# Attention probabilities turned by four transposing transfers a head in place of TensorE transposes

## The chip, the cores and the metric

The kernel runs on one core of a Trainium2 chip. The metric is the device time of one execution in microseconds. The names are those of the profile: PE is TensorE (PEld its weight loads), DVE is VectorE, ACT is ScalarE, POOL is GpSimd, SP is SyncE, which only issues transfers here.

## The reference

One layer of a vision-language model on x of 8 batches x 256 tokens x 256 features, with a context of 8 x 1601 keys x 128 features:

```
xn = layernorm(x)
q = rmsnorm((xn @ Wq), gq)          # 16 heads of 128
k = rmsnorm((ctx @ Wk), gk);  v = ctx @ Wv
attn = softmax(q k^T / sqrt(128))   # 256 queries x 1601 keys, per batch and head
x = x + tanh(g_xattn) * ((attn v) @ Wo)
y = layernorm(x)                    # then a mixture of 8 experts, top 1, and a shared expert
x = x + tanh(g_ffn) * (shared(y) + routed(y))
```

There are 8 x 16 = 128 pairs of batch and head; they are called heads below. The change touches only what lies between the exponentials and the product of the probabilities with the context, and what had to give way to it.

## The kernel before, in words

Every product that needs more than 16 bits is done as three fp16 products (`splits3`, lines 281 to 283): an operand is held as a high half (its fp16 value) and a low half (what is left, again in fp16). Wk is folded into the queries (`qp_hi`, `qp_lo`) and Wv with Wo into one matrix a head (`vo_hi`, `vo_lo`), so that a head works on the context itself.

A run has a setup, eight batches, and the experts. A batch has three stages. Keys: 13 tiles of keys give the squares of the keys (PE, ACT line 927, DVE line 1149), from which the inverse norms come. Queries: 16 heads of q, its sums of squares, and `qp`. Then the 16 heads.

A head has these steps, all with lines of the code printed below:

- `score` (PE): two tiles of 128 queries, four chunks of 400 or 401 keys each, 8 score steps of 3 matmuls into three rotating PSUM banks.
- `scaled` (DVE, line 1258): each score chunk times the keys' inverse norms (`rk_bcast`, loaded for each head by SP, line 352), written as fp32 to `sp`, with its maximum; `bias` (lines 1273, 1276) makes the exponential's bias of a query tile.
- `exps` (ACT, line 974): one exponential over 128 x 1601 for each query tile, in place, with its sum.
- `tr` (PE, line 692): fp32 transposes of the exponentials, 128 x 128 each, 26 a head in seven groups (two key tiles by two query tiles in a group, the last group one key tile), into three rotating PSUM banks.
- `p_hi` (ACT, line 982) and `p_rest` (DVE, line 1283): the high and low half of each group, out of PSUM.
- `pv` (PE): for each of the 13 key tiles three matmuls of 256 columns into one PSUM bank.
- `ot_hi`, `ot_rest`, `vo`, `add_head`: the head's output is split, multiplied with `vo`, and added to `x_all`.

The order of the work on PE, ACT and DVE within a head is written out by hand in `PE_STEPS`, `ACT_STEPS` and `DVE_STEPS` (lines 95 to 97). A letter is a step: C is `tr`, D is `pv`, S and N are score chunks of the next head and of the one after, V is `vo` of the head before; H is `p_hi`, X `exps` of the next head; L is `p_rest`, T and N are `scaled`, M is `bias`, A `add_head`, O the split of the output. The scores of the next head are thus made between the transposes and products of this one. `PE_LAST` and its like hold the order of a batch's last head, in which the context of the next batch is transposed (P).

SP issues, for each head, one broadcast load of the keys' inverse norms (800.5 KB), once a batch the context. POOL does the Newton steps of the inverse norms and then splits the experts' weights of 6 chunks a batch in DRAM, each chunk a load, two instructions and a store. In the setup the tokens of all eight batches are normalized, transposed and split (lines 1123 to 1133, 541, 912) before the first keys.

Of the kernel before, what the change touches and what calls it, by code (L numbers as in the profile page):

```python
# [23 lines left out]
F32 = mybir.dt.float32  # L24
# [35 lines left out]
def flamingo_layer(nc, x, ctx, g_xattn, g_ffn, Wq, Wk, Wv, Wo, gq, gk,  # L60
# [23 lines left out]
    SCORE_BANK = [0, 1, 2, 0, 1, 2, 0, 1]  # L84
# [22 lines left out]
    with top:  # L107
# [3 lines left out]
        def sb(name, shape, dt, stack=top):  # L111
# [5 lines left out]
        zeros = sb("zeros", [P, DM], F32)  # L117
# [7 lines left out]
        lnr = sb("lnr", [P, 3, NT], F32)  # L125
        one_col = sb("one_col", [P, 2 * HG - 1], F32)
# [7 lines left out]
        rs_rows = sb("rs_rows", [HG, SQ], F32)  # L134

# [7 lines left out]
        xnt_hi = sb("xnt_hi", [P, B, KT * SQ], F16, att)  # L143
        xnt_lo = sb("xnt_lo", [P, B, KT * SQ], F16, att)
# [19 lines left out]
        rkt = sb("rkt", [H, KV], F32, att)
        rq = sb("rq", [P, QT, H], F32, att)
        nrq = sb("nrq", [P, QT, H], F32, att)
        mx4 = sb("mx4", [P, QT, 4], F32, att)
        mx = sb("mx", [P, QT], F32, att)
        nbias = sb("nbias", [P, QT], F32, att)
        psum_p = sb("psum_p", [P, 2, QT], F32, att)  # L170
        rden = sb("rden", [P, QT], F32, att)
        ot_hi = sb("ot_hi", [P, SQ], F16, att)
        ot_lo = sb("ot_lo", [P, SQ], F16, att)
        att.close()
# [9 lines left out]
        xn2 = sb("xn2", [P, NT, DM], F32, ffn)  # L184
        ys_in = sb("ys_in", [P, NT, DM], F32, ffn)
# [10 lines left out]
        rwt_hi = sb("rwt_hi", [P, KT, E], F16, ffn)  # L196
        rwt_lo = sb("rwt_lo", [P, KT, E], F16, ffn)
# [26 lines left out]
        S_BANK, T_BANK, O_BANK, V_BANK = bank[0:3], bank[3:6], bank[6], bank[7]  # L224
# [19 lines left out]
        s_sc, s_scd, s_nb, s_exp, s_tr, s_hi, s_lo, s_pv, s_oh, s_ol, s_vo, s_acc = map(sem, (  # L244
            "score_ps", "score_used", "bias_ready", "exp_done", "pt_ps", "pt_hi_done",
            "pt_lo_done", "pv_done", "ot_hi_done", "ot_lo_done", "vo_done", "head_added"))
# [13 lines left out]
        paced_dve, paced_pe, paced_pool = sem("paced_dve"), sem("paced_pe"), sem("paced_pool")  # L260
# [24 lines left out]
        def group_parts(g):  # L285

            if 2 * g + 1 < FT:
                return [(P, slice(0, 2))]
            return [(KROWS[2 * g + i], slice(i, i + 1)) for i in range(2) if 2 * g + i < NKT]

# [22 lines left out]
        CONSTS = 12  # L313

        @block.sync
        def _(sp):
# [29 lines left out]
            with sp.Fori(0, NS) as j:  # L346
                sp.dma_start(xs_dram[ds(j * P, P), :], zeros[:, :]).then_inc(f_zero, 16)
# [57 lines left out]
        def _(pool):  # L405
# [12 lines left out]
            pool.memset(zeros[:, :], 0.0).then_inc(c_done, 1)  # L418
# [7 lines left out]
            n = 10  # L426
# [12 lines left out]
            flat = xn[:, :, :].rearrange("p t m -> p (t m)")  # L439
            w_f = flat[:, 0:CHUNK]  # L440
            w_16 = flat[:, CHUNK:2 * CHUNK].bitcast(F16).rearrange("p (s c) -> p s c", s=2)
            assert E % B == 0 and KT * F2 % CHUNK == 0 and CHUNK % DM == 0

            def split_weights(e, gate, up, down_w, n):
                for c in range(CHUNKS):
                    k, half = c // 2, c % 2
                    if c < 2 * KT:
                        src = (up if half else gate)[..., k * P:(k + 1) * P, :]
                        dst = w_f
                        if len(src.shape) == 3:  # L450
                            src = src.rearrange("a p f -> p (a f)")
                    else:
                        f = (c - 2 * KT) * (CHUNK // DM)
                        rows = down_w[..., f * P:f * P + CHUNK // DM * P, :]
                        dst = w_f.rearrange("p (f m) -> p f m", m=DM)
                        src = (rows.rearrange("a (f p) m -> p (a f) m", p=P) if len(rows.shape) == 3 else
                               rows.rearrange("(f p) m -> p f m", p=P))
                    pool.dma_start(dst, src).then_inc(w_loaded, 16)
                    pool.wait_ge(w_loaded, (n + c + 1) * 16)
                    pool.sem_inc(paced_pool, 1)  # L460
                    pool.tensor_copy(w_16[:, 0, :], w_f).then_inc(w_chain, 1)
                    pool.wait_ge(w_chain, (n + c) * 2 + 1)
                    pool.tensor_tensor(w_16[:, 1, :], w_f, w_16[:, 0, :], ALU.subtract).then_inc(w_chain, 1)
                    pool.wait_ge(w_chain, (n + c) * 2 + 2)
                    pool.dma_start(w16_dram[ds(e * P, P), :].rearrange("p (s c) -> p s c", s=2)[
                        :, :, c * CHUNK:(c + 1) * CHUNK], w_16).then_inc(w_stored, 16)
                    pool.wait_ge(w_stored, (n + c + 1) * 16)


            with pool.Fori(0, B) as b:  # L470
# [16 lines left out]
                for i in range(E // B):  # L487
                    e = b * (E // B) + i
                    w = gate_up[ds(e, 1)]
                    split_weights(e, w[:, :, 0:FF], w[:, :, FF:F2], down[ds(e, 1)], e * CHUNKS)  # L490
            split_weights(E, sh_gate, sh_up, sh_down, B * (E // B) * CHUNKS)
# [16 lines left out]
        def _(pe):  # L508
# [26 lines left out]
            for b in range(B):  # L535
                if b >= 2:
                    pe.wait_ge(xt_lo_s, b - 1)
                pe.wait_ge(xn_ready, b * QT + QT)
                for k in range(KT):
                    for t in range(QT):  # L540
                        m = pe.transpose(bank[5 + 2 * (b % 2)][:, k * SQ + t * P:k * SQ + (t + 1) * P],
                                         xn[:, (b * QT + t) % 4, k * P:(k + 1) * P], ident[:, :])
                m.then_inc(xt_ps, 1)
            pe.wait_ge(c_done, CONSTS)
            pe.wait_ge(vo_s, H // 2)
            pe.wait_ge(xt_lo_s, B)
            pe.wait_ge(w_split, 6)

            def ctx_t(b, c):
# [3 lines left out]
                elif c == 3:  # L553
                    pe.wait_ge(tp_lo, b * 4 + 1)
                for t in range(4 * c, min(4 * c + 4, NKT)):
                    r = KROWS[t]
                    m = pe.transpose(bank[c % 3][:, (t - 4 * c) * P:(t - 4 * c) * P + r], ctx_f[0:r, t, :],  # L557
# [12 lines left out]
            def keys(b, last_head=None):  # L570
# [3 lines left out]
                if last_head is not None:  # L574
                    last_head()
                with pe.Fori(1, FT) as t:
# [26 lines left out]
            def batch(b, last=False):  # L603

                def q_mm(h, u):
                    pe.wait_ge(q_lo_s, b * H + h + 1)
                    for k in range(KT):
# [3 lines left out]
                                    (xnt_hi[:, ds(b, 1), cols], xnt_lo[:, ds(b, 1), cols]),  # L611
# [36 lines left out]

                for u in range(2):
# [3 lines left out]
                pe.wait_ge(s_ol, b * H + 1)  # L653
# [18 lines left out]
                def score(h, k):  # L672
                    n8 = (b * H + h) * 8
                    t, (c0, cn) = k // 4, CH[k % 4]
                    last = {0: -2, 1: -1, 2: -3}.get(k, k - 3)
                    pe.wait_ge(s_scd, n8 + last + 17)
                    q0 = (qp_hi[:, ds(h, 1), t * P:(t + 1) * P], qp_lo[:, ds(h, 1), t * P:(t + 1) * P])
                    splits3(pe, S_BANK[SCORE_BANK[k]][:, 0:cn], q0,
# [849 lines left out]
```

## Time and profile before

| | us |
|---|---|
| median of 3 runs | 2493.09 (2491.74 to 2494.9) |
| the profiled execution, its own time | 2493.76 |
| its span, first to last instruction | 2492.2 |

| engine | busy us | share of the span | instructions |
|---|---|---|---|
| PE | 2328.5 | 93% | 16437 |
| DVE | 1912.6 | 77% | 5246 |
| ACT | 1475.9 | 59% | 2608 |
| POOL | 324.0 | 13% | 590 |

The profiled execution's own time is longer than its span by 1.6 us. A mean duration of a matmul is longer than what it adds to the engine's time, since matmuls overlap; what each adds is read in the chain of waits. One batch takes some 276 us of the span, the heads of it some 204.

### The profile page before, as it was taken

The numbers are of one execution on the slowest core, as the hardware profiler recorded it, in microseconds if no ns is written. First come the engines' busy times: TensorE is split into PE (matmuls) and PEld (weight loads), VectorE is DVE, ScalarE is ACT, GpSimd is POOL, SyncE is SP. The second block draws the span as 40 slices with busy tenths as digits, with TensorE's granted clock in tenths as the row PEclk, the third lists the DMA queues.
The fourth block names the chain that finished last, engine by engine and source line by source line (L and its number), as shares of the span: only waits on it lengthen the run. The fifth ranks groups of instructions, "written<-read, shape, count | busy, mean of one in ns | idle before, by whom it ended". The sixth has DMA issues, their size and how long they took to land.

```text
span 2492.2 us, 59203 instructions
## 1 busy us (share of the span) xinstructions
PE 2328.5 (93%) x16437; PEld 1592.9 (64%) x16437; DVE 1912.6 (77%) x5246; ACT 1475.9 (59%) x2608; POOL 324.0 (13%) x590
## 2 busy tenths in 40 slices
PE   4999999999999999999999999999999998999897
PEld 3467755776477756776477756776577756776564
DVE  6778886888788887888788877888688788886433
ACT  3755575556655575556655675557655674555332
POOL 2130003100230013100220013000220012300202
PEclk6999999999999999999999999999999999999998
DMA  5041103210131103210131104210221002324212
GB/s 197 24 132 70 53 1 102 89 61 27 43 117 66 53 1 111 87 66 14 60 113 66 40 1 133 79 65 1 82 104 57 36 24 99 126 90 170 101 56 79
DMA packets 61463, 180.29 MB, mean 72 GB/s; under 512 B 6912, under 2 KB 34704, under 8 KB 60176
## 3 DMA queue, kind: packets, MB, share of 16 engines
q1 hardware_dynamic: 51152, 146.01, 16.6%
q0 software_dynamic: 10176, 32.51, 4.0%
q8 instruction: 80, 1.31, 0.2%
q14 instruction: 55, 0.45, 0.1%
HBM read 153.30 MB, written 25.20 MB: 72 GB/s over the span
## 4 chain that ended last, share of the span: by engine, by line
PE 78%; ACT 8%; issue 7%; DVE 5%; ACTq 1%; DMA 1%; SPq 0%; DVEq 0%
PE bank L281 21%; PE bank L282 19%; PE bank L283 19%; PE bank L692 15%; ACT sp L974 5%; PE bank L620 2%; DVE pt_lo L1283 1%; ACT pt_hi L982 1%; PE bank L646 1%; DVE sp L1258 1%; DMA qp_lo<-in_L_xattn_Wo_dram 1%; DVE ht_lo L1451 1%; PE bank L813 0%; DVE xn L1128 0%; PE bank L557 0%
## 5 line engine op out<-in xcount | busy, mean ns | idle before, releaser
L982 ACT ACTIVATE pt_hi<-bank 128x512 f16<-128x512 f32 (+1 forms) x896 | 505.6, 564 | 633.4 <-PE bank L692 633.0
L1283 DVE TENSOR_TENSOR pt_lo<-bank,pt_hi 128x512 f16<-128x512 f32 (+1 forms) x896 | 580.3, 648 | 171.8 <-ACT pt_hi L982 171.1
L1258 DVE CUSTOM_DVE_ANT_0 sp<-bank,rk_bcast 128x400 f32<-128x400 f32 (+1 forms) x1024 | 563.2, 569 | 37.1 <-PE bank L283 34.8
L692 PE MATMUL bank<-ident,sp 128*128 128x128 f32 (+1 forms) x3328 | 516.4, 275 | 42.2 <-ACT sp L974 42.2
L281 PE MATMUL bank<-pt_hi,ctx_hi 128*128 128x256 f16 (+1 forms) x1664 | 455.5, 274 | 29.2 <-DVE pt_lo L1283 21.9
L974 ACT ACTIVATE sp<-sp,nbias,rq 128x1601 f32<-128x1601 f32 x256 | 438.7, 1714 | 51.6 <-DVE nbias L1276 51.6
L692 PEld LDWEIGHTS bank<-ident,sp 128*128 128x128 f32 (+1 forms) x3328 | 388.2, 141 | 111.7 <-issue 89.1
L283 PE MATMUL bank<-pt_hi,ctx_lo 128*128 128x256 f16 (+1 forms) x1664 | 453.3, 272 | 0.0
L282 PE MATMUL bank<-pt_lo,ctx_hi 128*128 128x256 f16 (+1 forms) x1664 | 453.1, 272 | 0.0
L281 PE MATMUL bank<-ctxt_hi,qp_hi 128*128 128x400 f16 (+1 forms) x1024 | 343.6, 336 | 12.0 <-DVE mx L1258 6.1
L283 PE MATMUL bank<-ctxt_hi,qp_lo 128*128 128x400 f16 (+1 forms) x1024 | 341.7, 334 | 0.0
L282 PE MATMUL bank<-ctxt_lo,qp_hi 128*128 128x400 f16 (+1 forms) x1024 | 341.5, 333 | 0.0
L1149 DVE TENSOR_REDUCE ssk<-k_sq 128x512 f32 (+2 forms) x416 | 269.1, 685 | 4.7 <-ACT k_sq L927 4.6
L927 ACT ACTIVATE k_sq<-bank 128x512 f32<-128x512 f32 (+1 forms) x416 | 248.3, 597 | 31.2 <-PE bank L283 11.0
L281 PEld LDWEIGHTS bank<-pt_hi,ctx_hi 128*128 128x128 f16 (+1 forms) x1664 | 161.3, 97 | 148.7 <-DVE pt_lo L1283 101.8
L308 POOL TENSOR_TENSOR ssc<-ssc 128x208 f32<-128x208 f32 x24 | 12.7, 530 | 1340.7 <-DVE ssc L303 1337.8
L282 PEld LDWEIGHTS bank<-pt_lo,ctx_hi 128*128 128x128 f16 (+1 forms) x1664 | 162.8, 98 | 20.3
L283 PEld LDWEIGHTS bank<-pt_hi,ctx_lo 128*128 128x128 f16 (+1 forms) x1664 | 162.4, 98 | 19.4
L281 PE MATMUL bank<-wk_hi,ctxt_hi 128*128 128x512 f16 (+1 forms) x416 | 158.5, 381 | 1.5 <-DVE ctxt_lo L1140 1.5
L283 PE MATMUL bank<-wk_hi,ctxt_lo 128*128 128x512 f16 (+1 forms) x416 | 158.4, 381 | 0.0
L282 PE MATMUL bank<-wk_lo,ctxt_hi 128*128 128x512 f16 (+1 forms) x416 | 158.4, 381 | 0.0
L283 PEld LDWEIGHTS bank<-ctxt_hi,qp_lo 128*128 (+1 forms) x1024 | 99.7, 97 | 75.5 <-issue 1.1
(223 smaller groups left out, 3138.1 us busy)
## 6 DMA issues: line engine op xcount, KB each, us to landing
rk_bcast<-keys_inverse_norms SPq DMA_DIRECT2D x128, 800.5 KB, 4.2
split_weights<-xn POOLq DMA_DIRECT2D x54, 256.0 KB, 2.5
w<-split_weights SPq DMA_DIRECT2D x8, 1536.0 KB, 16.1
xn<-_L_ffn_gate_up_proj_dram POOLq DMA_DIRECT2D x32, 256.0 KB, 2.9
ctx_f<-in_ctx_dram SPq DMA_DIRECT2D x8, 768.0 KB
xn<-in_L_ffn_down_proj_dram POOLq DMA_DIRECT2D x16, 256.0 KB, 3.2
sorted_tokens<-zeros SPq DMA_DIRECT2D x23, 128.0 KB, 2.1
xs_in<-sorted_tokens SPq DMA_DIRECT2D x23, 128.0 KB, 2.0
```

The source lines that it names most:

```text
L281: pe.matmul(ps, lhs[0], rhs[0], start=start, stop=False)
L282: pe.matmul(ps, lhs[0], rhs[1], start=False, stop=False)
L283: return pe.matmul(ps, lhs[1], rhs[0], start=False, stop=stop)
L620: pe.matmul(bank[6][0:HG, 0:SQ], one_col[:, HG - 1 - h % HG:2 * HG - 1 - h % HG], q_sq[:, h % 4, :], start=(h % HG == 0), stop=(h % HG == ...
L646: m = pe.transpose(bank[7][0:H, o:o + r], ssc[0:r, 1, t * H:(t + 1) * H], ident[0:r, 0:r])
L692: m = pe.transpose(T_BANK[g % 3][0:r, s * SQ + q * P:s * SQ + (q + 1) * P], SP[u][q][:, t * P:t * P + r], ident[:, :])
L927: act.activation(k_sq[0:r, g, :], bank[g][0:r, :], ACT.Square).then_inc(kn_sq, 1)
L974: act.activation(SP[u][q][:, :], SP[u][q][:, :], ACT.Exp, bias=nbias[:, q:q + 1], scale=rq[:, q, ds(h, 1)], accum_out=psum_p[:, u, q:q + 1 ...
L982: m = act.activation(pt_hi[0:r, g, w, :], T_BANK[g % 3][0:r, :].rearrange("p (s q) -> p s q", s=2)[:, w, :], ACT.Copy)
L1149: dve.tensor_reduce(ssk[0:r, ds(t, 1), g * 4:(g + 1) * 4], k_sq[0:r, g, :].rearrange("p (h d) -> p h d", h=4), X, ALU.add).then_inc(kn_sum, 1)
L1258: dve.tensor_tensor_reduce(SP[u][q][:, c0:c0 + cn], S_BANK[SCORE_BANK[k]][:, 0:cn], RK[u][:, c0:c0 + cn], 1.0, NEG, ALU.mult, ALU.max, mx4 ...
L1283: m = dve.tensor_tensor(pt_lo[0:r, g, w, :], T_BANK[g % 3][0:r, :].rearrange("p (s q) -> p s q", s=2)[:, w, :], pt_hi[0:r, g, w, :], ALU.s ...
```

## The change

After the exponentials, ACT writes the high half of the probabilities in query rows (`pq_hi`, 128 x 1601 fp16, one copy for each query tile) and DVE the low half (`pq_lo`, one subtraction for each query tile; both inputs now lie in SBUF). SP then issues four transposing transfers a head, SBUF to SBUF, each 128 x 1664 fp16 (416 KB; 63 columns are zero padding): high and low half of either query tile, in the order hi 0, lo 0, hi 1, lo 1. They land in `pt_hi` and `pt_lo`, which are now double buffered by head. `pv` of a head waits until all four have landed. The PE transposes, their seven high and seven low pieces a head, and their three PSUM banks go; the scores get a fourth bank.

Around it: `ot_rest` and `add_head` of a head now come in the next head's steps; SP's order in a head is the load of the inverse norms for the head after the next, then the four transposing transfers; the last head's `pv` comes after the first key tile of the next batch; to make room in SBUF, the tokens of one batch only are held as fp16 halves and made one batch ahead, not all in the setup, and several buffers share memory. SP waits for the zeroing of a DRAM buffer before its loop.

The core of the diff:

```diff
-    PE_STEPS = "C0 S4 V C1 D0 C2 S5 S6 D1 C3 D2 C4 S7 D3 C5 D4 N0 N1 C6 D5 N2 D6 N3"
-    ACT_STEPS = "H0 H1 H2 X0 H3 H4 H5 H6 X1 O"
-    DVE_STEPS = "L0 M0 A L1 T4 L2 T5 T6 L3 L4 T7 M1 L5 N0 L6 N1 N2 N3 O"
+    PE_STEPS = "S4 S5 V S6 S7 D0 D1 D2 N0 D3 D4 D5 N1 D6 D7 D8 N2 D9 D10 D11 N3 D12"
+    DVE_STEPS = "T0 O T1 L T2 T3 M0 T4 A T5 T6 T7 M1 K"
+    PE_LAST = "V P0 P1 P2 P3 Q"
+    DVE_LAST = "O L A P0 P1 P2 P3 Q"
...
+            def transposes(b, h, u):
+                n = b * H + h
+                sp.wait_ge(s_pv, n + 1)
+                for q in range(QT):
+                    sp.wait_ge(s_hi, 2 * n + q + 1)
+                    sp.sem_inc(paced_sp, 1)
+                    sp.dma_start_transpose(pt_hi[:, u, q, :, :], pq_hi[q][:, :]).then_inc(pt_ld[u][q], 16)
+                    sp.wait_ge(s_lo1 if q else s_lo0, n + (3 if q else 1))
+                    sp.sem_inc(paced_sp, 1)
+                    sp.dma_start_transpose(pt_lo[:, u, q, :, :], pq_lo[q][:, :]).then_inc(pt_ld[u][q], 16)
...
-                with sp.Fori(1, H // 2) as j:
+                with sp.Fori(0, H // 2 - 1) as j:
                     for u in range(2):
-                        load_rk(b, 2 * j + u, u)
+                        load_rk(b, 2 * j + 2 + u, u)
+                        transposes(b, 2 * j + u, u)
+                for u in range(2):
+                    transposes(b, H - 2 + u, u)
...
-                def tr(h, u, g):
...
+                def pv(h, u, t):
                     n = b * H + h
-                    pe.wait_ge(s_lo, n * 7 + g + 8)
-                    if g == 0:
+                    if t == 0:
                         pe.wait_ge(s_ol, n + 1)
                         pe.wait_ge(rq_guess, 2 * b + 2)
+                        for q in range(QT):
+                            pe.wait_ge(pt_ld[u][q], 16 * (n - u) + 64)
+                        pe.sem_inc(paced_pe, 1)
+                    r = KROWS[t]
+                    m = splits3(pe, O_PS[u].rearrange("p (q c) -> p q c", q=QT), (ctx_hi[0:r, t, :], ctx_lo[0:r, t, :]),
+                                (pt_hi[0:r, u, :, t, :], pt_lo[0:r, u, :, t, :]), start=(t == 0), stop=(t == NKT - 1))
...
-                def p_hi(h, g):
+                def p_hi(h, u, q):
                     n = b * H + h
+                    act.wait_ge(pt_ld[1 - u][q], 16 * (n + u) + 32)
+                    act.wait_ge(s_exp, 2 * n + q + 3)
+                    act.activation(pq_hi[q][:, 0:KV], SP[u][q][:, :], ACT.Copy).then_inc(s_hi, 1)
...
-                def p_rest(h, g):
+                def p_lo0(h, u):
                     n = b * H + h
+                    dve.wait_ge(s_hi, 2 * n + 1)
+                    dve.tensor_tensor(pq_lo[0][:, 0:KV], SP[u][0][:, :], pq_hi[0][:, 0:KV], ALU.subtract).then_inc(s_lo0, 1)
+
+                def p_lo1(h, u):
+                    n = b * H + h
+                    dve.wait_ge(s_hi, 2 * n + 2)
+                    dve.tensor_tensor(pq_lo[1][:, 0:KV], SP[u][1][:, :], pq_hi[1][:, 0:KV], ALU.subtract).then_inc(s_lo1, 1)
```

In `DVE_STEPS` after, T is `scaled` of the next head (eight chunks), K and L are `p_lo0` of the next head and `p_lo1` of this one, O and A belong to the head before.

## Rows read from the trace of the kernel before

**Rows 1.** The page: busy time by engine, TensorE's clock over the span.
```profile
PE 2328.5 (93%) x16437; PEld 1592.9 (64%) x16437; DVE 1912.6 (77%) x5246; ACT 1475.9 (59%) x2608; POOL 324.0 (13%) x590
...
PEclk6999999999999999999999999999999999999998
```

**Rows 2.** Chain of waits: start us, us, what; an even head's second exponential, two batches.
```profile
158.24 1.18 ACT sp L974
...
183.81 1.18 ACT sp L974
...
434.51 1.18 ACT sp L974
```

**Rows 3.** Stretches: us, then busy us of each engine, granted clock, DMA share, GB/s.
```profile
158.24:311.24 153.00, 148.20 (x1142) 111.94 (x1140) 126.05 (x384) 90.28 (x145) 10.94 (x14) 1.00 0.21 75
```

**Rows 4.** Chain of waits in one head: transposes, then score and pv matmuls.
```profile
160.16 0.65 PE bank L692 x4
160.82 0.17 PE bank L281
...
161.32 0.11 PE bank L281
...
161.98 0.44 PE bank L692 x4
...
170.33 0.23 PE bank L692 x2
```

**Rows 5.** Groups by line in 158.24 to 311.24 us, 12 heads: busy us, mean ns.
```profile
L1283 DVE TENSOR_TENSOR pt_lo<-bank,pt_hi 128x512 f16<-128x512 f32 (+1 forms) x84 | 54.5, 648 | 16.0 <-ACT pt_hi L982 16.0
L1258 DVE CUSTOM_DVE_ANT_0 sp<-bank,rk_bcast 128x400 f32<-128x400 f32 x96 | 52.9, 568 | 3.2 <-PE bank L283 3.1
...
L982 ACT ACTIVATE pt_hi<-bank 128x512 f16<-128x512 f32 (+1 forms) x85 | 47.8, 562 | 64.0 <-PE bank L692 64.0
...
L974 ACT ACTIVATE sp<-sp,nbias,rq 128x1601 f32<-128x1601 f32 x24 | 41.1, 1713 | 0.0
...
L1303 DVE SCALAR_TENSOR_TENSOR x_all<-bank,rden,x_all 128x256 f32 x24 | 10.5, 479 | 0.7
...
L1276 DVE TENSOR_SCALAR nbias<-mx,nrq 128x1 f32<-128x1 f32 x24 | 5.1, 214 | 5.1 <-DVE mx L1273 4.8
...
L1273 DVE TENSOR_REDUCE mx<-mx 128x1 f32<-128x4 f32 x24 | 3.6, 152 | 1.5
```

**Rows 6.** Lines 1242 and 969, SBUF to fp16 in SBUF: duration ns min/median/max.
```profile
L1242 DVE TENSOR_TENSOR ctx_lo<-ctx_f,ctx_hi x24: 276/958/959, 118.2 to 2056.7; 128x768 f16<-128x768 f32 x16, 65x128 f16<-65x128 f32 x8
L969 ACT ACTIVATE ctx_hi<-ctx_f x24: 310/843/856, 117.3 to 2055.1; 128x768 f16<-128x768 f32 x16, 65x128 f16<-65x128 f32 x8
```

**Rows 7.** The page: queue (packets, MB, share) and issues (KB each, us to landing).
```profile
q1 hardware_dynamic: 51152, 146.01, 16.6%
...
rk_bcast<-keys_inverse_norms SPq DMA_DIRECT2D x128, 800.5 KB, 4.2
...
sorted_tokens<-zeros SPq DMA_DIRECT2D x23, 128.0 KB, 2.1
```

**Rows 8.** Stretches: the last 52 us, whose transfers move rows of 256 fp32 numbers.
```profile
2440.00:2492.00 52.00, 34.32 (x215) 20.82 (x213) 19.05 (x37) 9.46 (x18) 15.32 (x16) 0.87 0.29 89
```

**Rows 9.** Line 352, SP's issue of a load: duration ns min/median/max.
```profile
L352 SPq DMA_DIRECT2D rk_bcast<-keys_inverse_norms x128: 332/333/833, 119.7 to 2235.6; - x128
```

**Rows 10.** Instructions in order of time: a batch's head 0, last scaled, first pv.
```profile
408.05 0.58 DVE L1258 CUSTOM_DVE_ANT_0 sp<-bank,rk_bcast 128x400 f32<-128x400 f32 x1
...
413.35 0.28 PE L281 MATMUL bank<-pt_hi,ctx_hi 128*128 128x256 f16 x1 [0.53 <-DVE pt_lo L1283]
```

**Rows 11.** Instructions in order of time: setup's tokens, POOL's split of Wq, first context transposes.
```profile
37.30 8.53 POOL L435 TENSOR_TENSOR wq_lo<-sp,wq_hi 128x1024 f16<-128x1024 f32 x4 [23.98 <-ACT wq_hi L908]
39.63 1.11 PE L541 MATMUL bank<-ident,xn 128*128 128x128 f32 x4 [3.99 <-DVE xn L1128]
...
56.80 2.94 PE L557 MATMUL bank<-ident,ctx_f 128*128 128x128 f32 x13 [1.56 <-issue]
```

More of the change, by code:

```diff
@@ L425, in _ @@
             pool.memset(upto[:, :, :], 1.0).then_inc(c_done, 1)
-            n = 10
+            for t in range(QT):
+                pool.memset(pq_hi[t][:, KV:KPAD], 0.0).then_inc(c_done, 1)
+                pool.memset(pq_lo[t][:, KV:KPAD], 0.0).then_inc(c_done, 1)
+            n = 10 + 2 * QT
             pool.wait_ge(c_done, n)
@@ L436, in _ @@
                                    ).then_inc(w_split, 1)
[L439 to L467, printed above, removed]
@@ L470, in _, with load_weights @@
-            with pool.Fori(0, B) as b:
+            assert KT * F2 % CHUNK == 0 and CHUNK % DM == 0 and CHUNKS % 2 == 0 and 2 * CHUNKS <= H and E == B
+            def load_weights(gate, up, down_w, c, n):
+                k, half = c // 2, c % 2
+                if c < 2 * KT:
+                    src = (up if half else gate)[..., k * P:(k + 1) * P, :]
+                    dst = w_f[:, :]
+                    if len(src.shape) == 3:
+                        src = src.rearrange("a p f -> p (a f)")
+                else:
+                    f = (c - 2 * KT) * (CHUNK // DM)
+                    rows = down_w[..., f * P:f * P + CHUNK // DM * P, :]
+                    dst = w_f[:, :].rearrange("p (f m) -> p f m", m=DM)
+                    src = (rows.rearrange("a (f p) m -> p (a f) m", p=P) if len(rows.shape) == 3 else
+                           rows.rearrange("(f p) m -> p f m", p=P))
+                if not among_first(n, 1):
+                    pool.wait_ge(w_stored, n * 16)
+                pool.dma_start(dst, src).then_inc(w_loaded, 16)
@@ L471, in _, with batch @@
+            def batch(b, last=False):
                 chain = Chain(pool, pool_chain, b * POOL_STEPS, carrier=paced_pool)
@@ L486, in _ @@
                 assert chain.n == POOL_STEPS, chain.n
[L487 to L491, printed above, removed]
+                w = gate_up[ds(b, 1)]
+                parts = [(b, w[:, :, 0:FF], w[:, :, FF:F2], down[ds(b, 1)])]
+                if last:
+                    parts.append((E, sh_gate, sh_up, sh_down))
+                for i, (e, gate, up, down_w) in enumerate(parts):
+                    for c in range(CHUNKS):
+                        n = (b + i) * CHUNKS + c
+                        load_weights(gate, up, down_w, c, n)
+                        split_weights(e, c, n)
+            batch(0)
+            with pool.Fori(1, B - 1) as b:
+                batch(b)
+            batch(B - 1, last=True)
             pool.wait_ge(f_zero, 16 * NS)
@@ L909, in _, with tokens_hi @@
                                ).then_inc(w_hi_s, 1)
-            for b in range(B):
+            def tokens_hi(b):
                 act.wait_ge(xt_ps, b + 1)
-                act.activation(xnt_hi[:, b, :], bank[5 + 2 * (b % 2)][:, :], ACT.Copy).then_inc(xt_hi_s, 1)
+                act.activation(xnt_hi[:, :], bank[5][:, :], ACT.Copy).then_inc(xt_hi_s, 1)
+            tokens_hi(0)
             act.wait_ge(ld["small"], 64)
@@ L927, in squares @@
                         act.activation(k_sq[0:r, g, :], bank[g][0:r, :], ACT.Square).then_inc(kn_sq, 1)
-                with act.Fori(0, FT) as t:
+                squares(0, P)
+                if last_ot is not None:
+                    last_ot()
+                with act.Fori(1, FT) as t:
                     squares(t, P)
@@ L1010, in batch @@
                 head(H - 2, 0)
-                head(H - 1, 1, steps=ACT_END if last else ACT_LAST)
-                if not last:
-                    keys(b + 1)
+                for step in (ACT_END if last else ACT_LAST).split():
+                    kind, i = step[0], int(step[1:] or 0)
+                    if kind == "P":
+                        ctx_t_hi(b + 1, i)
+                    elif kind == "Q":
+                        tokens_hi(b + 1)
+                    elif kind == "G":
+                        token_hi(i, bank[i % 2])
+                if last:
+                    ot_hi_of(H - 1, 1)
+                else:
+                    keys(b + 1, lambda: ot_hi_of(H - 1, 1))
             with act.Fori(0, B - 1) as b:
@@ L1115, in _ @@
             dve.wait_ge(ln_aggr, NT)
-            v, y, w = (ssc[:, i, 0:NT] for i in range(3))
+            v, y, w = (lnx[:, i, :] for i in range(3))
             setup(dve.tensor_scalar(v, mv[:, :, 1], EPS, None, ALU.add))
@@ L1305, in add_head, with head @@
                     m.then_inc(s_acc, 1)
-                def head(h, u, more=True, add=True, steps=DVE_STEPS):
+                def head(h, u, add=True, steps=DVE_STEPS):
                     for step in steps.split():
@@ L1311, in head @@
                             scaled(h + 1, 1 - u, i)
-                        elif kind == "N" and more:
-                            scaled(h + 2, u, i)
                         elif kind == "M":
@@ L1332, in batch @@
                         bias(0, k // 4)
-                for k in range(AHEAD):
-                    scaled(1, 1, k)
+                p_lo0(0, 0)
+                if not last:
+                    dve.wait_ge(xt_ps, b + 1)
+                    tokens_norm(b + 1)
                 head(0, 0, add=False)
```

279 lines of the change are left out of this document (136 added, 143 removed).

## The prediction

> **What bounds the kernel now.** The page first: PE is busy 93% of the span at full clock, the next engine 77% [rows 1]. The chain of waits next, since a share over the span says nothing of a stage: the same exponential comes back every 25.57 us, so a head takes 12.78, and the next batch repeats it 276.3 us later [rows 2]. Sixteen heads are 204 us of these, eight batches of them 1636 of 2492 us, so the heads are where the change is worth anything. There PE is busy 148.2 of 153.0 us, DVE 126.05, ACT 90.3 [rows 3]: 12.35, 10.50 and 7.52 us of a head's 12.75. PE bounds, DVE is close behind, ACT has room.
>
> **What goes from PE.** What a matmul adds to the chain is 0.44 us for a group of four transposes, 0.23 for the last two, 0.17 for a score matmul and 0.11 for one of pv [rows 4]. Transposes: 6 x 0.44 + 0.23 = 2.87 us, and 0.2 more at the first group of each head (0.65), which waits for the exponential. What stays: 24 x 0.17 + 39 x 0.11 + 6 x 0.11 for vo = 9.0 us. PE could thus run a head in 9.0 us and the bound moves.
>
> **What DVE does then.** Out go seven low pieces, 54.5 / 12 = 4.54 us a head [rows 5]. In come two subtractions of 128 x 1601 with both inputs in SBUF. The nearest row has the same kinds: 958 ns for 768 elements, 276 for 128 [rows 6], 1.066 ns an element, so 958 + 833 x 1.066 = 1846 ns, 3.69 us for two. From the busy union: 10.50 - 4.54 + 3.69 = 9.65 us. That is the low end, since the old pieces overlapped their neighbours. The high end adds the durations that stay: scaled 52.9, add_head 10.5, nbias 5.1, max 3.6, and 17.3 more for the accumulator reads, the output's split and the denominators (what the view's smaller groups add up to), 89.4 / 12 = 7.45, with 3.69 makes 11.14, and the waits inside the chain of maximum and bias, (5.1 + 1.5) / 12 = 0.55 [rows 5], make 11.7. I take 10.9, between the two, as most of the overlap (scaled behind scaled) stays.
>
> **ACT.** Out go 47.8 / 12 = 3.98 us [rows 5], in come two copies of 1601 elements: 843 + 833 x 0.833 = 1.54 us by the row of line 969 [rows 6], at most the exponential's 1.71 [rows 5]. 7.52 - 3.98 + 3.1 (to 3.4) = 6.6 to 7.0 us. Hidden under DVE's 10.9; without that cover it would be the last of the engines to bound.
>
> **The transfers, which no row shows.** Each of the four moves 416 KB from SBUF to SBUF through a transposition. Low end, by bytes alone: between 128 KB (2.1 us to landing) and 800.5 KB (4.2) [rows 7] a KB costs 3.1 ns, so 1.3 us of the queue and 3.0 us to landing. Nearer, by pieces: a row of a 128-column block has 256 bytes, so a transfer is 1664 pieces, 104 for each of 16 engines. The last stretch moves 1 KB rows: 0.29 x 52 x 16 = 241 us of engine time for 89 x 52 = 4.63 MB, 53 ns a packet [rows 8]; the whole queue has 2854 bytes a packet and 0.166 x 2492 x 16 / 51152 = 129 ns [rows 7]. The line through both gives 21 ns for 256 bytes, 104 x 21 = 2.2 us. High end, if a piece costs as much as the queue's mean packet: 104 x 129 ns = 13.4 us. I take 2.2, between plain small packets and the bytes, as it lies nearest to the small-packet row; whether a transposition costs more than a plain copy of such pieces is the open point. The load of the inverse norms is 800.5 x 3.1 = 2.5 us a head. So the queue needs 4 x 2.2 + 2.5 = 11.3 us a head (7.7 at the low end). SP issues five transfers in place of one; at 0.33 us each [rows 9] 1.7 us, nothing; for a transposing one that price too is only a floor.
>
> The Trainium skill speaks of this on two pages that disagree. "DMA: Bandwidth & Descriptors", section "Latency and other measured facts", gives a transposing transfer 261 GB/s; an estimate from it is 1.6 us each, 9.0 us a head with the load, and DVE would stay the bound. "VectorE: DVE Perf Modes", section "The three transpose paths", gives one 128 x 128 block 1309 ns by DMA against 390 on TensorE; if blocks did not overlap, an estimate from it is 52 x 1.309 = 68 us a head. No row here shows either.
>
> **The new wait.** pv of a head waits for lo 1. In DVE's new order a head's time t0 is followed by T0, O, T1, L: 0.5 + 0.8 + 0.5 + 1.85 = 3.7 us. Landing by 2.1 - 0.4 + 2.2 = 3.9 us more, D0 can start at 7.6. Behind it on PE stands N0, the next-but-one head's first chunk, for which DVE waits at t0 plus a period: D0 to D2 and N0 are 9 x 0.11 + 3 x 0.17 = 1.5, ready at 9.1 against 10.9. Slack 1.8 us, so a landing of up to 5.7 us costs nothing and each us beyond lengthens every head by one. PE stands idle meanwhile, which costs nothing while the clock holds.
>
> **A head after:** DVE 10.9, the queue 11.3, both near; SP's order puts the big load ahead of hi 0 and part of it runs in gaps. I take 11.2.
>
> **Ends of a batch.** At its start pv of head 0 came 5.3 us after the last scaled chunk [rows 10]; now M1 0.6, the exponential 1.9, hi 1.6, lo 1.85 and a landing of 3.9 give 9.9. DVE goes on with head 1 meanwhile, so only part shows. At its end the last pv stands behind one key tile. Together I take 3 us a batch lost (0 to 8).
>
> **Setup.** The tokens of eight batches hold the chain until the context transposes at 56.8 us. With one batch they would be done at some 43 us, but POOL's split of Wq ends at 37.3 + 8.5 = 45.8, and the context transposes also wait for it [rows 11]. They start at about 48: 9 us saved. The tokens of later batches, 0.8 + 0.7 on DVE and 1.1 on PE, go into the batch ends above.
>
> **Sum.** 16 x (12.78 - 11.2) = 25.3 us a batch, less 3, is 22.3; eight are 178; with 9, 187. The profiled execution took 2493.8 us, 0.7 over the median: 2493.8 - 187 - 0.7 = 2306 us.
>
> **Rivals.**
> 1. *The queue is the bound and the kernel is slower.* Mechanism: the four transpositions run one behind another at t us each, on the engines or at their issue on SP, and a head takes 4 t + 2.5. From t = 2.6 us on that is more than 12.78. At t = 4 a head takes 18.5: 2493 + 128 x 5.7 = 3220 us; at t = 4.7 it is 3560. For it: no row prices a transposition, the high end is 13.4, and t need only exceed my value by a fifth. Against it: by bytes t is half of that. If SP had to issue by block, 52 issues of 0.33 [rows 9] are 17.2 us, plus 0.33, 3090 us.
> 2. *Late but still a gain.* t of 2.3 to 2.5, or landings over 5.7 us, since the split weights (6 chunks of 512 KB, 9.5 us of the queue a batch) share the engines: a head of 11.9, 16 x 0.9 - 3 = 11.4 a batch, 2393 us. For it: the queue is at its limit in my own sum.
> 3. *DVE alone sets the pace*, t at 1.3 to 1.6 and DVE at 10.4: 16 x 2.38 - 1 = 37 a batch, 2188 us. For it: ACT's copies and DVE's waits run side by side; against: the gaps between DVE's instructions are kept.
> 4. *PE's clock falls* in the idle time before pv. Where PE was busy 34.3 of 52 us the clock was 0.87 on average [rows 8], that is a part of the time at 1.2 GHz; in the heads PE would be busy 9.0 of 11.2. At half clock its 9.0 would be 18 us; at 0.95 it is 9.5, still under DVE. It adds at most to rival 2.
>
> **Chances.** My forecast 0.40, rival 2 0.09, rival 3 0.07, rival 4 0.01: faster 0.57. Rival 1 0.39, of it 0.08 for the issue by block. The rest, 0.04, is a queue that just eats the gain, within 0.2%: 5 us, about what a measurement of this kernel can tell from no change. The forecast's own range, with rival 2, is 2210 to 2400. The range reaches to 3400, t of 4.3, since rival 1 holds most of what is left; it leaves out some 0.07 below 2210 (rival 3) and 0.12 above.
>
> **What would show it.** The transfers' own rows: time to landing near 4 us and 2.2 us apart, the DMA share in the heads near 0.9 or under it. A repeat of 22.4 us for two heads in the chain of waits, with DVE's lines in it and line 692 gone; low halves of 1.85 us each; context transposes at some 48 us. Wrong would be: PE waiting for the transfers for several us a head, SP's transposing issues far over 0.33 us, the chain full of transfers; or low halves well over 1.85 us because two inputs in SBUF cost more at 1601 elements.

## The result and the profile after

The changed kernel takes 2936.24 us (median of 4 runs, 2927.98 to 2943.57) against 2493.99 (4 runs): 1.177 times the time before, 95% interval 1.174 to 1.181. I had forecast a gain of 187 us; it is a loss of 442. The profiled execution took 2943.57 us.

The page of the changed kernel (busy times, TensorE's clock in 40 slices, queue, transfers):

```profile
span 2942.0 us, 49459 instructions
...
PE 2211.2 (75%) x13109; PEld 1340.3 (46%) x13109; DVE 1826.7 (62%) x4606; ACT 1415.1 (48%) x1968; POOL 354.4 (12%) x594
...
PEclk9988898988888898889988798988998898987999
...
q1 hardware_dynamic: 919504, 364.18, 54.9%
...
pt_hi<-pq_hi SPq DMA_TRANSPOSE x256, 4.4
pt_lo<-pq_lo SPq DMA_TRANSPOSE x256, 4.2
```

No engine is at its limit any more: PE fell from 93% to 75% [rows 1], its transposes being gone, DVE is at 62%, the queue at 55%. When the time grows by 442 us and every engine's share falls, the engines wait for one another more than before; where, the chain of waits has to show. The granted clock of the whole run was 0.984 before and is now 0.876.

SP's store of the inverse norms marks the batches (start us, us):

```profile
105.36 0.34 SPq L368 DMA_DIRECT2D keys_inverse_norms<-k_sq  x1
438.19 0.36 SPq L368 DMA_DIRECT2D keys_inverse_norms<-k_sq  x1
769.23 0.36 SPq L368 DMA_DIRECT2D keys_inverse_norms<-k_sq  x1
```

A batch takes 332.8 and 331.0 us, before 276.3 [rows 2]; the first store comes 12 us earlier than before (it was at 117.35). Eight times 55.6 less 12 is 433 of the 442 us. A head takes some 16 us in place of 12.78.

DVE's waits in total over the run (us, times, longest), first of the kernel before, then of the changed one, and the groups of lines of DVE and ACT (busy us, mean ns, idle before):

```profile
DVE ot_lo L1290 <- ACT ot_hi L1001: 18.6, 15, 1.6
```
```profile
DVE ot_lo L1326 <- ACT ot_hi L1009: 642.0, 128, 6.1
```
```profile
L1292 DVE CUSTOM_DVE_ANT_0 sp<-bank,rk_bcast 128x400 f32<-128x400 f32 (+1 forms) x1024 | 554.2, 572 | 79.8 <-PE bank L289 56.1 <-DVE pq_lo L1316 1.8
...
L1003 ACT ACTIVATE pq_hi<-sp 128x1601 f16<-128x1601 f32 x256 | 394.8, 1542 | 18.7 <-DMA pt_lo<-pq_lo 10.5
...
L1316 DVE TENSOR_TENSOR pq_lo<-sp,pq_hi 128x1601 f16<-128x1601 f32 x128 | 235.7, 1842 | 12.3 <-ACT pq_hi L1003 12.3
L1321 DVE TENSOR_TENSOR pq_lo<-sp,pq_hi 128x1601 f16<-128x1601 f32 x128 | 235.3, 1838 | 0.5 <-ACT pq_hi L1003 0.5
```

One wait of DVE stands out: 128 times, 5.0 us each, before the split of a head's output (`ot_lo`). It is there once a head and was 18.6 us in the whole run before. The chain of waits shows what it belongs to (start us, us, what), through two heads, from split to split to split:

```profile
190.69 0.06 DVE ot_lo L1326
...
197.81 0.37 PE bank L287
198.18 0.21 PE bank L288
...
203.95 0.11 PE bank L288
...
207.27 0.39 ACT ot_hi L1009
...
207.69 0.06 DVE ot_lo L1326
...
209.06 0.05 DVE pq_lo L1321
...
212.54 2.25 issue
214.79 0.37 PE bank L287
215.16 0.21 PE bank L288
...
217.70 0.11 PE bank L287
...
222.62 0.39 ACT ot_hi L1009
```

And the second of them in order of time, DVE, SP and PE, with the idle time before an instruction in brackets:

```profile
207.69 0.42 DVE L1326 SCALAR_TENSOR_TENSOR ot_lo<-bank,ot_hi 128x256 f16<-128x256 f32 x1 [6.01 <-ACT ot_hi L1009]
...
208.97 1.83 DVE L1321 TENSOR_TENSOR pq_lo<-sp,pq_hi 128x1601 f16<-128x1601 f32 x1
...
210.90 1.43 SPq L364 DMA_TRANSPOSE pt_lo<-pq_lo  x1
...
214.79 0.37 PE L287 MATMUL bank<-pt_hi,ctx_hi 128*128 128x256 f16 x1 [2.25 <-issue]
```

Read it as a circle. The output of a head can be split when its last pv is done (207.2). In DVE's order the split (O) stands ahead of the low half of the next head (L, 208.97). That low half is the last of the four pieces; its transfer is issued at 210.90, and pv starts at 214.79, 3.9 us later. The 13 pv steps with their four score steps end at 222.5, and there the next split waits: 15.35 us from split to split. While the transfer is under way PE idles 2.25 us, and behind that idle time a pv matmul adds 0.21 us, not 0.11, for 2.9 us: TensorE runs at 1.2 in place of 2.4 GHz. This is one of the short rounds. In the one before it, behind the same idle time of 2.26 us, the matmuls stay slow for 6.0 us (197.81 to 203.81), pv takes 9.4 us in place of 7.7, and the round 17.0 us (190.69 to 207.69). The rounds between 174 and 338 us run from 15.35 to 17.03 us, 16.3 on average. A stretch as long as the longer round (columns as in [rows 3]) has the clock at 0.80 and PE busy 12.35 us with what I had priced at 9.0:

```profile
199.37:216.31 16.94, 12.35 (x71) 7.70 (x70) 9.91 (x28) 7.09 (x7) 0.00 (x0) 0.80 0.67 149
```

### The profile page after: what moved, and what is told of

Same layout as the page of the kernel before. It is cut to its first block, busy times and chain, and to the rows that moved or that the text cites. A ratio compares the mean times of both kernels' runs of the same rounds, so it can differ in the third digit from the quotient of the medians.

```text
span 2942.0 us, 49459 instructions
## 1 busy us (share of the span) xinstructions
PE 2211.2 (75%) x13109; PEld 1340.3 (46%) x13109; DVE 1826.7 (62%) x4606; ACT 1415.1 (48%) x1968; POOL 354.4 (12%) x594
## 4 chain that ended last, share of the span: by engine, by line
PE 62%; issue 20%; DVE 8%; SPq 3%; DMA 3%; ACT 3%; DVEq 1%; ACTq 0%
PE bank L287 21%; PE bank L288 19%; PE bank L289 19%; DVE sp L1292 3%; DMA pt_lo<-pq_lo 3%; PE bank L647 2%; ACT ot_hi L1009 2%; SPq L361 1%; SPq L364 1%; DVE pq_lo L1321 1%; DVE rden L1329 1%; DMA qp_lo<-in_L_xattn_Wo_dram 0%; PE bank L673 0%; DVE ht_lo L1492 0%; ACT pq_hi L1003 0%
## 5 line engine op out<-in xcount | busy, mean ns | idle before, releaser
L287 PE MATMUL bank<-pt_hi,ctx_hi 128*128 128x256 f16 (+1 forms) x1664 | 533.2, 320 | 312.2 <-issue 245.2
L287 PE MATMUL bank<-ctxt_hi,qp_hi 128*128 128x400 f16 (+1 forms) x1024 | 385.0, 376 | 302.6 <-DVE mx L1292 298.1
L289 PE MATMUL bank<-pt_hi,ctx_lo 128*128 128x256 f16 (+1 forms) x1664 | 534.2, 321 | 0.0
L288 PE MATMUL bank<-pt_lo,ctx_hi 128*128 128x256 f16 (+1 forms) x1664 | 533.8, 321 | 0.0
L1326 DVE SCALAR_TENSOR_TENSOR ot_lo<-bank,ot_hi 128x256 f16<-128x256 f32 x128 | 54.4, 425 | 642.0 <-ACT ot_hi L1009 642.0
L1003 ACT ACTIVATE pq_hi<-sp 128x1601 f16<-128x1601 f32 x256 | 394.8, 1542 | 18.7 <-DMA pt_lo<-pq_lo 10.5
L287 PEld LDWEIGHTS bank<-ctxt_hi,qp_hi 128*128 (+1 forms) x1024 | 108.4, 106 | 443.5 <-DVE mx L1292 416.1
L1009 ACT ACTIVATE ot_hi<-bank 128x256 f16<-128x256 f32 x128 | 49.2, 384 | 500.1 <-PE bank L289 500.1
L1176 DVE TENSOR_REDUCE ssc<-k_sq 128x512 f32 (+2 forms) x416 | 265.0, 683 | 14.8 <-ACT k_sq L946 10.4
L1316 DVE TENSOR_TENSOR pq_lo<-sp,pq_hi 128x1601 f16<-128x1601 f32 x128 | 235.7, 1842 | 12.3 <-ACT pq_hi L1003 12.3
L1321 DVE TENSOR_TENSOR pq_lo<-sp,pq_hi 128x1601 f16<-128x1601 f32 x128 | 235.3, 1838 | 0.5 <-ACT pq_hi L1003 0.5
```

The lines of the kernel that those rows point to most:

```text
L287: pe.matmul(ps, lhs[0], rhs[0], start=start, stop=False)
L288: pe.matmul(ps, lhs[0], rhs[1], start=False, stop=False)
L289: return pe.matmul(ps, lhs[1], rhs[0], start=False, stop=stop)
L1003: act.activation(pq_hi[q][:, 0:KV], SP[u][q][:, :], ACT.Copy).then_inc(s_hi, 1)
L1009: act.activation(ot_hi[:, :], O_PS[u], ACT.Copy, scale=1.0 / P_SCALE).then_inc(s_oh, 1)
L1176: dve.tensor_reduce(ssk[0:r, ds(t, 1), g * 4:(g + 1) * 4], k_sq[0:r, g, :].rearrange("p (h d) -> p h d", h=4), X, ALU.add).then_inc(kn_sum, 1)
```

## The experiments

Times in one table; each stands beside runs of the kernel before on the same chip (medians of 2492.8 to 2494.0). The medians are of four runs for after, e1, e7, e9, e11 and e12, of two for the others. e4, e6 and e7 lie within 2% of the kernel before. e3 and e4 leave out loads and e10 leaves out the turning; they are there for their times alone.

| run | edit | us | ratio to before, interval |
|---|---|---|---|
| after | | 2936 | 1.177 (1.174 to 1.181) |
| e1 | O behind L | 2655 | 1.066 (1.063 to 1.069) |
| e2 | pv in one go | 2798 | 1.122 (1.120 to 1.124) |
| e3 | no norm loads | 2934 | 1.176 (1.172 to 1.181) |
| e4 | e1 + e3 | 2532 | 1.015 (1.012 to 1.018) |
| e5 | e1 + filler | 2629 | 1.055 (1.050 to 1.059) |
| e6 | e1, load behind | 2533 | 1.016 (1.013 to 1.019) |
| e7 | e5 + e6 | 2474 | 0.992 (0.990 to 0.994) |
| e8 | after + filler | 2741 | 1.099 (1.097 to 1.102) |
| e9 | e7, weights later | 2421 | 0.971 (0.970 to 0.973) |
| e10 | e7, plain copies | 2390 | 0.959 (0.957 to 0.960) |
| e11 | e9, T2 ahead of L | 2394 | 0.961 (0.959 to 0.962) |
| e12 | e11, less filler | 2401 | 0.963 (0.961 to 0.966) |

### Is it the circle or the queue: e1, e2, e3

```diff
-    DVE_STEPS = "T0 O T1 L T2 T3 M0 T4 A T5 T6 T7 M1 K"
+    DVE_STEPS = "T0 T1 L O T2 T3 M0 T4 A T5 T6 T7 M1 K"
```
(and "L O A" in place of "O L A" in the two other orders.)

> VectorE splits the output of the head before (O) after the low half of this head (L) and no longer ahead of it. Theory, the loop: a head's first pv waits for lo 1, lo 1 waits in VectorE's order behind O of the head before, O waits for that head's last pv; so the period is L 1.85 + landing 3.9 + pv with its score steps 6.4 to 7.7 + split of the output 1.2 + T1 0.7 and so on, 15.3 to 16.9 us. With O behind L the loop is open: a head falls to what the queue or VectorE needs, 4 x 2.35 + 2.7 = 12.1 or 10.9 us, 2936 - 128 x 4.1 = about 2400 us. Rival, the queue or SP's issues of the transposing transfers already set the 16.3 us: within 30 us of 2936.

```diff
-    PE_STEPS = "S4 S5 V S6 S7 D0 D1 D2 N0 D3 D4 D5 N1 D6 D7 D8 N2 D9 D10 D11 N3 D12"
+    PE_STEPS = "S4 S5 V S6 S7 D0 D1 D2 D3 D4 D5 D6 D7 D8 D9 D10 D11 D12 N0 N1 N2 N3"
```

> TensorE makes the 13 pv steps of a head in one go and the four score steps N0 to N3 behind them, nothing else. The loop: the last pv ends 4 x 0.51 = 2.0 us earlier, of which 0.6 is lost as T0 ahead of O then waits for N0; 1.4 us a head off, about 2760 us. The queue or SP as the bound: within 30 us of 2936.

```diff
-                        load_rk(b, 2 * j + 2 + u, u)
...
-                        dve.wait_ge(rk_ld[u], 8 * (n - u) + 16)
+                        if among_first(h, 2):
+                            dve.wait_ge(rk_ld[u], 16 * b + 16)
```

> The inverse norms are loaded for the first two heads of a batch only, later heads use what lies there (wrong values, same work). It takes 2.5 us a head from the queue, right ahead of hi 0. The loop, which hangs on lo 1 with an empty queue ahead of it: within 60 us of 2936. The queue as the bound: 128 x 2.5 off, about 2620 us.

e3: 2934 us, 2 us from the changed kernel, where the queue as the bound had asked for 320 less. e2: 138 us less, against 176 expected and 0 by the rival; shortening only what stands between the first and the last pv shortens the run. e1: 281 us less. DVE's wait for the split of the output, 642.0 us in the changed kernel, fell to 110.1 in e1, and its wait for score chunks became the longest:

```profile
DVE sp L1292 <- PE bank L289: 221.2, 127, 4.8
DVE ot_lo L1326 <- ACT ot_hi L1009: 110.1, 72, 4.6
```

So the circle is what sets the changed kernel's head, and the queue is not. But e1 gave only half of what opening the circle should: 2655 where I expected 2400. Something else came next.

### What comes next: e4, e5, e6, e7

> e1 and e3 together: O behind L, and no loads of inverse norms beyond the first two heads of a batch (wrong values, same work). If the queue is the bound once the loop is open, 1.2 to 2.5 us a head less than e1 (150 to 300 us), down to VectorE's 10.9 us a head; if VectorE is, the same as e1 within 30 us.

e4 gave 2532 us, 123 less than e1: what e3 had shown to be free in the closed circle is not free in the open one. SP's issues in e1 show why (start us, us):

```profile
196.52 0.34 SPq L353 DMA_DIRECT2D rk_bcast<-keys_inverse_norms  x1
197.21 1.64 SPq L361 DMA_TRANSPOSE pt_hi<-pq_hi  x1
199.09 3.64 SPq L364 DMA_TRANSPOSE pt_lo<-pq_lo  x1
202.92 1.52 SPq L361 DMA_TRANSPOSE pt_hi<-pq_hi  x1
204.66 1.73 SPq L364 DMA_TRANSPOSE pt_lo<-pq_lo  x1
...
209.98 0.35 SPq L353 DMA_DIRECT2D rk_bcast<-keys_inverse_norms  x1
```
```profile
208.93 0.27 PE L287 MATMUL bank<-pt_hi,ctx_hi 128*128 128x256 f16 x1 [2.07 <-issue]
```

The load goes out 0.7 us ahead of hi 0, and all five go out one behind another: lo 0 holds SP for 3.64 us, and the head's first pv starts at 208.93, 12.4 us behind the load. From 206.4 to 209.98 SP issues nothing. The load of a head fits in that gap. The edit of e6:

```diff
                     for u in range(2):
-                        load_rk(b, 2 * j + 2 + u, u)
                         transposes(b, 2 * j + u, u)
+                        load_rk(b, 2 * j + 2 + u, u)
```

> e1 with SP issuing the load of the inverse norms behind the four transposing transfers of a head and not ahead of them. If e4's 124 us came from the load standing ahead of hi 0 in the queue, most of it comes here too, without leaving work out: about 2560 us. If it came from the load's share of the queue as such, within 30 us of 2655.

e6 took 2533 us, the same as e4 with no loads at all. It was the load's place ahead of hi 0, not its share. The clock was tried beside it (with a W between S7 and D0 in `PE_STEPS`):

```diff
+                        elif kind == "W":
+                            for _ in range(14):
+                                pe.matmul(bank[4][:, 0:SQ], wkt_hi[:, 0, :], wk_hi[:, 0:SQ], start=True, stop=True)
```

> e1 with 14 matmuls of 256 columns into an unused PSUM bank on TensorE between S7 and D0, 1.5 us of work in the 2.1 us of idle time before a head's first pv (their results are not used). In e1 the first 14 or so matmuls behind that idle time take 0.21 and 0.33 us in place of 0.11 and 0.17, 1.5 us a head. If the lower clock is paid on the path, 1 to 1.5 us a head less than e1's 2655, about 2500 us, granted clock above 0.95; if e1 is bound by the queue alone, the clock rises and the time stays within 30 us.

> e5 and e6 together. If clock and load add up: about 2410 to 2450 us, below the 2494 of the kernel before. If the queue (4 x 2.3 + 2.6 = 11.8 us a head) and the batch ends (13 us a batch longer than before) hold it: 2490 to 2550.

e5 gave 26 us of the 128 or more that I expected, which is what the rival had allowed (within 30 us): the granted clock of the profiled execution rose from 0.894 to 0.937, but in e1 pv waits for the five transfers, and a faster pv then waits longer. PE's idle time before pv is 268 us over the whole run of e1 and 193 in e5, although the filler alone takes up some 185 us (an estimate, 1680 matmuls at 0.11). With the load moved (e7 against e6) the same filler gave 59 us, and e7 at 2474 us is 0.8% under the kernel before. That lies between the two ranges I had written down for e7 (2410 to 2450 and 2490 to 2550): clock and load add up in part.

### What the clock costs in the closed circle: e8

> The changed kernel itself with the same 14 matmuls between S7 and D0, output split as it was (O ahead of L). In the closed loop the pv stretch counts in full, and at full clock it is 1.3 us shorter (6.4 in place of 7.7 in the heads where it started slow): 2936 - 128 x 1.3 = about 2770 us. If the clock is only a symptom: within 30 us of 2936.

2741 us, 196 less, more than the 166 expected: 14 matmuls whose result nobody reads, put into TensorE's idle time, take 6.7% off the changed kernel. Nothing else differs, so the low clock was on the path. This is 196 of the 442 us; in the 247 that are left the circle is still closed, at nearly full clock (0.98 from 170 to 320 us). It does not add to the 281 us of e1: with the circle open, the clock costs less (26 us in e5, 59 in e7).

### The rest: e9, e10, e11, e12

In e7 heads after the sixth come every 11.6 us, but the first ones of a batch are slow, and the split of the weights stands beside them, with some of GpSimd's instructions longer than elsewhere. GpSimd in order of time, e7:

```profile
178.12 2.06 POOL L479 CAST w<-w_f 128x512 f16<-128x512 f32 x1 [4.66 <-DMA w_f<-in_L_ffn_down_proj_dram]
```

and two stretches of e7, during the split and over a longer time (columns as in [rows 3]):

```profile
190.00:196.00 6.00, 5.54 (x33) 3.95 (x34) 2.50 (x6) 3.08 (x3) 3.31 (x3) 0.72 1.11 291
```
```profile
170.00:320.00 150.00, 136.33 (x1018) 97.59 (x1016) 123.04 (x331) 87.93 (x90) 9.28 (x9) 0.98 0.96 208
```

The queue is full in the first (a share of 1.11), and the clock is at 0.72 behind a late pv.

```diff
+                if not last:
+                    pool.wait_ge(s_scd, (b + 1) * (H * 8) + 16)
+                    pool.sem_inc(paced_pool, 1)
                 w = gate_up[ds(b, 1)]
```

> e7 with GpSimd starting the split of a batch's expert weights only when the batch's last score chunk is done (the last batch's as before), so that its 12 transfers of 256 KB a batch run while keys and queries are made, where the queue is nearly idle. In e7 five intervals between heads took 17.5, 11.8, 15.5, 11.6 and 15.8 us while the split ran and 11.6 after it (14.3 to 12.0 in the second batch). If the split's share of the queue makes the difference: 6 to 14 us a batch, seven batches, 2474 - 40 to 100 = 2375 to 2435 us, heads 3 to 6 at 11.6 us. If the first heads are late for another reason (the pipeline filling): within 10 us of 2474.

2421 us, 53 less than e7, inside the range; the intervals of the first batch from the second head on became 13.2, 12.1, 11.6, 11.6. The split did cost it. e9 moves its transfers and GpSimd's instructions together and does not tell them apart; e10 below does. DVE's wait for the load of the inverse norms, now the last in SP's order, fell with it, from the first line (e7) to the second (e9):

```profile
DVE sp L1295 <- DMA rk_bcast<-keys_inverse_norms: 45.8, 24, 4.5
```
```profile
DVE sp L1298 <- DMA rk_bcast<-keys_inverse_norms: 14.7, 13, 3.2
```

```diff
-                    sp.dma_start_transpose(pt_hi[:, u, q, :, :], pq_hi[q][:, :]).then_inc(pt_ld[u][q], 16)
+                    sp.dma_start(pt_hi[:, u, q, :, :].rearrange("p t k -> p (t k)"), pq_hi[q][:, :]).then_inc(pt_ld[u][q], 16)
```
(and the same for the low half.)

> e7 with each of the four transposing transfers a head replaced by a plain copy of the same 416 KB from and to the same places (not transposed, so the values are wrong). It prices the transposition: if a transposing transfer costs the queue no more than its bytes, the DMA share and the time stay as in e7 (2474); if the 256-byte pieces cost, as 2.2 us against 1.3 us in the sum, the four take 3.6 us less of the queue a head, the share falls to about 0.65 and a head to VectorE's 10.5 to 11.3 us, 2350 to 2440 us. Time to landing 3.0 us in place of 4.2.

The page of e10, and a stretch of it:

```profile
q1 hardware_dynamic: 124880, 364.15, 41.1%
...
pt_hi<-pq_hi SPq DMA_DIRECT2D x256, 416.0 KB, 2.7
pt_lo<-pq_lo SPq DMA_DIRECT2D x256, 416.0 KB, 2.9
```
```profile
210.00:320.00 110.00, 100.98 (x753) 73.30 (x753) 89.79 (x235) 66.31 (x74) 0.00 (x0) 0.98 0.47 180
```

The queue's own time is its share times the span. Less what it had before (0.166 x 2492 = 414 us, [rows 7]) and over 512 transfers: (0.549 x 2942 - 414) / 512 = 2.35 us for a transposing transfer, (0.411 x 2389 - 414) / 512 = 1.11 us for a plain copy of the same bytes. Turning doubles the price. The sum takes the rest of the queue's work as unchanged; the queue's time in e7 and e9 (1607 us each) and in the changed kernel (1615) bears that out. The time fell by 84 us to 2390, mostly at the start of the batches, where the intervals from the second head on are 12.9, 11.6, 11.9, 11.6 us. The split of the weights stands there as in e7, GpSimd's instructions too, so what had made these heads slow in e7 was the full queue and not GpSimd's instructions. (A plain copy also lands 1.4 us earlier and takes SP 0.46 us to issue; the 84 us hold all three.) The steady heads stay at 11.6 us, where I had expected 10.5 to 11.3, with the queue at 0.47, where I had expected about 0.65. So in e7 and e9 the queue no longer sets a steady head. In e9 the next wait of DVE is that of the low half for ACT's high half (below), since bias, exponential and high half take longer than K, T0 and T1:

```profile
DVE pq_lo L1327 <- ACT pq_hi L1009: 92.2, 107, 1.7
```

Hence e11:

```diff
-    DVE_STEPS = "T0 T1 L O T2 T3 M0 T4 A T5 T6 T7 M1 K"
+    DVE_STEPS = "T0 T1 T2 L O T3 M0 T4 A T5 T6 T7 M1 K"
```

> e9 with one more scaled chunk (T2) ahead of the low half L on VectorE. In e9 L waits 0.84 us a head for ScalarE's high half, the only long wait that VectorE has there, and e10 (queue at 0.47) has the same 11.6 us a head as e7 (0.96), so what sets it is the round from VectorE's bias over the exponential and the high half to the low half and TensorE's pv. If that wait is on the path: 0.5 us a head less, about 2360 us. If the path goes through TensorE (9.0 us of work and the 1.5 us of filler) or the queue (0.91 in e9): within 15 us of 2421.

> e11 with 8 filler matmuls a head in place of 14. If TensorE is on the path with its filler, 0.3 to 0.6 us a head less than e11, if the clock stays high. If the idle time of 1 us before a head's pv lowers the clock again, 50 to 150 us more than e11 and a granted clock under 0.94.

e11: 2394 us, 27 less than e9 where 60 was the expectation and 15 the limit of the rival: part of the wait was on the path. Two heads take 22.8 us. DVE now waits 88.0 us for score chunks from PE instead; what sets these last 11.4 us was not followed further. e12, with 8 filler matmuls, cannot be told from e11 (the intervals overlap) where some 40 to 75 us less were expected if the filler counted, so TensorE's filler is not on the path and eight are enough to hold the clock (1.00 in the stretch from 170 to 320 us for both). Batches of e11 are 263 us.

## Why the prediction was wrong, by its own steps

**The new wait: the step that failed.** I followed what stands behind pv on PE only to N0, found 9.1 against 10.9 us, and called the rest slack. Behind D12 stands the split of the output, and in DVE's new order, which I had written down in the same paragraph (T0, O, T1, L, with 0.8 us for O), that split stands ahead of L. I priced O by its duration and not by what it waits for: the last pv of the head before. With it the circle is L 1.83 + 0.1 + landing 3.9 + pv with its scores 6.3 + output split 1.4 + T1 0.5 = 14.0, already over the 12.78 of before, and 15.35 to 17.0 with the slow clock. The whole circle could be worked out from the order of steps and the durations that I had. e1 shows the step: it moves one letter and takes 281 us off. e2, which shortens only the way from the first to the last pv, takes 138.

**Rival 4, the clock: mis-sized.** I priced half clock at 0.95 on average and under DVE's cover, "adds at most to rival 2". In the heads it was 0.80 to 0.89, and in a closed circle there is no cover: 196 us (e8). The other sentence, that idle time before pv costs nothing while the clock holds, named the condition; the clock did not hold, and that cost was put at nothing.

**DVE's and ACT's durations were right, DVE's sum was high.** Low halves 1.84 us against 1.85; high halves 1.54 against 1.54. A head of the changed kernel has DVE busy 9.9 us (the stretch above), and one of e7 9.5 (123.04 us of 150, heads of 11.6), near the low end of 9.65 and not at the 10.9 that I took. Setup 12 us against 9.

**The transfers: right, and not what decided.** 2.35 us of the queue against 2.2; a 256-byte piece costs 2.35 x 16 / 1696 = 22 ns against the 21 of my line through two rows (868,352 packets more than before, 1696 a transfer). Landing 4.2 to 4.4 against 3.9. Rival 1, slower by the queue, had the right sign for a reason that did not hold: from t = 2.6 us on it was to bind, t is 2.35, and e3 shows the changed kernel indifferent to 2.5 us a head less of the queue. So the 0.39 on that rival was not foresight of this. (Its figure for t = 4.7 is a slip, too: 4 x 4.7 + 2.5 makes 3584 us and not 3560.)

**The issue: priced too low.** 0.33 us [rows 9] was called a floor; a transposing issue in the changed kernel is 1.28 us at least, 1.5 to 1.7 in the median and up to 8.9. What that alone costs no run isolates.

**The queue sum hid an order.** 11.3 us a head was the right load (e7's 0.96 of 11.6 us is 11.1), but I took the load ahead of hi 0 for harmless; it cost 122 us once the circle was open (e6).

**A head of 11.2 us** was within reach: 11.6 in e7 and e9, 11.4 in e11. **The ends of a batch** were 3 us by my sum, 0 to 8 by its bounds. In e11 a head saves 1.38, 16 of them 22 us, a batch 276.4 - 263.0 = 13.4: they cost 9 us, three times my sum and beyond its bounds. The split of the weights in the heads' stretch costs 7 to 8 us a batch on top (e9, 53 us over seven batches), a collision that I had only put into rival 2.

Rules of the Trainium skill, weighed again: "DMA: Bandwidth & Descriptors", section "Latency and other measured facts", gives a transposing transfer 261 GB/s where a middle dimension is not contiguous, and about 350 to 400 where all is; here 416 KB in 2.35 us are 181 GB/s, and plain copies 384. "VectorE: DVE Perf Modes", section "The three transpose paths", gives 1309 ns a block; 13 blocks here take 2.35 us of the queue and have landed 4.2 to 4.4 us behind their issue, so blocks overlap and that figure cannot be multiplied.

## What to carry to other kernels

When a step becomes a transfer with 4 us to landing, draw the whole circle that it closes: from its issue to the use, through every engine's order of steps, back to what makes its next input; each step that waits on the far side of the use counts with its wait, not with its duration. A low share on every engine is a reason to look for such a circle, and here moving one step behind another opened it (2936 to 2655 us). A few matmuls that nobody reads, in TensorE's idle time, are worth trying where its work is on the path (196 us here), and big loads belong in the queue's gap behind the urgent transfers, not ahead of them (122 us in e6), as long as they still come in time (45.8 us of waits for them in e7).

## What the runs showed of the hardware

- A transposing transfer of 128 x 1664 fp16 within SBUF: 2.35 us of all 16 engines (181 GB/s), 1696 packets, 4.2 to 4.4 us to landing, 1.28 us of SP at the least to issue (median 1.5 to 1.7). A plain copy of the same bytes: 1.11 us, 144 packets, 2.7 to 2.9 us to landing, 0.46 us to issue.
- Behind 2.25 us of idle time TensorE's matmuls of 256 columns added 0.21 us in place of 0.11, for 2.9 us in one head and for 6.0 in the one before, granted clock 0.84 from 170 to 320 us. With 14 filler matmuls in that place it was 0.98 in the same stretch (e8); with the circle open it was 0.86 without filler (e1), 0.95 with 14 (e5), and 1.00 with 14 and with 8 once the other waits were short (e11, e12).
- GpSimd's cast of 128 x 512 took 0.6 us where no such subtraction ran. One that started at 178.12 us (e7), 0.22 behind the start of one of DVE's subtractions (177.90 to 179.72), took 2.06 and ended 0.46 us behind it; one at 146.12 us in the changed kernel took 1.23 and ended 0.46 us behind the subtraction of 145.06 to 146.89. It looks as if GpSimd waits while DVE reads two inputs from SBUF; no run tried it alone, and on DVE's side the subtraction kept its 1.82 us. Other instructions of DVE did not keep theirs: its 128 x 2 product (line 1331), 0.23 us in the median, took 0.93 at 158.57 us of the changed kernel and ended 0.02 us behind GpSimd's subtraction of 158.33 to 159.48, and 0.57 at 475.31, again 0.02 us behind GpSimd's end.
